# Two load queues, reordered initial loads and a reordered weight preparation in a five-stage audio tower

### Which function is being tuned?

```python
X1 = layernorm(X, g1, b1); Xkv = X1[:, :128]; Xq = X1[:, 128:]      # 128 and 247 tokens
Q = einsum('bqd,hde->bhqe', Xq, Wq) + bq                            # 4 heads
K = einsum('bkd,hde->bhke', Xkv, Wk) + bk
V = einsum('bkd,hde->bhke', Xkv, Wv) + bv
Z = concat_heads(softmax(Q @ K.T / sqrt(128)) @ V) @ Wo + bo + Xq
h = layernorm(Z, g2, b2) @ Wf + bf
h = h + autocorrelation(layernorm(h))          # Wa, ba, Fourier tables
h = h + modulated_experts(layernorm(h))        # stage 3, see below
h = h + self_attention(layernorm(h))
h = h + expert_choice_ffn(layernorm(h))        # Wg, W1, W2

# stage 3 uses the instruction tokens (16 x 128) only through their means
router_gamma = mean(ins @ rmod_w, 0); gam = mean(ins @ gamma_w.T, 0)
bet = einsum('nh,ehd->ed', ins, beta_w) / 16
mod = gam * (xf @ expert_w + expert_b) + bet
```

### What does the change do?

SyncE issues Wk, Wq, Wv, Wo and then the tokens of the first sequences; the remaining big loads are issued between later token loads (steps 2 to 7). ScalarE issues the small vectors, the rows and the small router inputs. The vectors g1, b1, g2, b2, the biases and the expert biases are loaded as 41 rows of 128 and transposed to columns on PE with one transpose, in place of loads that place one element per partition. DVE's evictions of the prepared weights come behind the normalisation of sequences 0 and 1; the router preparation on PE and DVE moves into steps 1 and 2 of stage A. The wait for weights and tables goes from step 0 of stage A to step 0 of stage B; PE waits for the router preparation at step 3.

```diff
-    PREP, MAIN = 16, 17
+    SMALL, ROWS, ROUTE, MAIN = 9, 3, 5, 12
...
+        NCOL = 4 + 3 * H + E + E * FC
+        cols = sb("cols", [D, NCOL + 1])
+        small = sb("small", [NCOL, D])
...
         def _(sp):
-            prep = [(wv, ...), (wo, ...), (wq[:, :, :], ...), (wk, ...),
-                    (cols[:, 0:1], g1.unsqueeze(1)), (cols[:, 1:2], b1.unsqueeze(1)),
...
-            for dst, src in prep:
-                sp.dma_start(dst, src, allow_slow_non_contiguous=True).then_inc(w_prep, 16)
...
-            for dst, src in main:
-                sp.dma_start(dst, src, allow_slow_non_contiguous=True).then_inc(w_main, 16)
-            sp.wait_ge(w_zero, 1)
-            for c in range(C):
-                sp.dma_start(ebz[c * E:(c + 1) * E, c, :], expert_b).then_inc(w_eb, 16)
+            for dst, src in ((wk, Wk.rearrange("h d e -> d h e")), (wq[:, :, :], Wq.rearrange("h d e -> d h e"))):
+                sp.dma_start(dst, src).then_inc(w_qk, 16)
+            for dst, src in ((wv, Wv.rearrange("h d e -> d h e")), (wo, Wo.rearrange("(h e) d -> e h d", h=H))):
+                sp.dma_start(dst, src).then_inc(w_vo, 16)
+
+            def late(t):
+                if t == 2:
+                    for dst, src in ((beta, beta_w.rearrange("e h d -> h e d")),
+                                     (wx[:, :, :], expert_w.rearrange("e l d -> l e d"))):
+                        sp.dma_start(dst, src).then_inc(w_route, 16)
+                if t == 3:
+                    sp.wait_ge(w_zero, 1)
+                    for c in range(C):
+                        sp.dma_start(ebz[c * E:(c + 1) * E, c, :], expert_b).then_inc(w_eb, 16)
+                main = {3: [(wf[:, :], Wf), (wa[:, :], Wa), (wg[:, :], Wg), (gatew[:, :], gate_w)],
+                        4: [(fwd[:, 0, :, :], tab_fwd_cos.rearrange("(c p) f -> p c f", c=C)),
+                            (fwd[:, 1, :, :], tab_fwd_sin.rearrange("(c p) f -> p c f", c=C))],
+                        5: [(inv[:, 0, :], tab_inv_cos), (inv[:, 1, :], tab_inv_sin)],
+                        6: [(w1[:, :, :], W1.rearrange("e d f -> d e f"))],
+                        7: [(w2[:, :, :, :], W2.rearrange("e (c f) d -> f e c d", c=FC))]}
+                for dst, src in main.get(t, ()):
+                    sp.dma_start(dst, src).then_inc(w_main, 16)
 
             def load(t, r):
...
+                if isinstance(t, int):
+                    late(t)
...
         def _(act):
+            at = 0
+            for src in (g1.unsqueeze(0), b1.unsqueeze(0), g2.unsqueeze(0), b2.unsqueeze(0), bq, bk, bv, eb2,
+                        eb1.rearrange("e (c f) -> (e c) f", c=FC)):
+                act.dma_start(small[at:at + src.shape[0], :], src).then_inc(w_small, 16)
+                at += src.shape[0]
+            for dst, src in ((borow, rows(bo, P)), (b1row, rows(b1, P)), (g1row[:, :], rows(g1, P))):
+                act.dma_start(dst, src).then_inc(w_rows, 16)
+            for dst, src in ((insT, ins[0]), (rmod, rmod_w), (gam_w, gamma_w)):
+                act.dma_start(dst, src).then_inc(w_route, 16)
+            for dst, src in ((bfrow[:, :], rows(bf, P)), (barow[:, :], rows(ba, P))):
+                act.dma_start(dst, src).then_inc(w_main, 16)
...
         def _(pool):
-            pool.wait_ge(w_prep, 16 * PREP)
+            pool.wait_ge(w_rows, 16 * ROWS)
...
         def _(pe):
-            pe.wait_ge(c_set, 4)
-            pe.wait_ge(w_prep, 16 * PREP)
-            mm(bank[1][:, 0:1], insT, ninv, start=True, stop=True)
-            tr(bank[2][:, 0:E], gam_w, ident[0:E, 0:E]).then_inc(p_mm, 1)
+            pe.wait_ge(c_set, 3)
+            pe.wait_ge(w_small, 16 * SMALL)
+            tr(bank[1][:, 0:NCOL], small[:, :], ident[0:NCOL, 0:NCOL]).then_inc(p_mm, 1)
             pe.wait_ge(p_af, 4)
+            pe.wait_ge(w_qk, 32)
             for at, raw in ((0, wq), (3, wk), (4, wv)):
+                if raw is wv:
+                    pe.wait_ge(w_vo, 32)
...
+            def means():
+                pe.wait_ge(w_route, 16 * ROUTE)
+                pe.wait_ge(p_tl, 9)
+                mm(bank[1][:, 0:1], insT, ninv, start=True, stop=True)
+                tr(bank[2][:, 0:E], gam_w, ident[0:E, 0:E]).then_inc(p_mm, 1)
+
+            def modulation():
+                pe.wait_ge(p_cp, 2)
...
+                last.then_inc(p_mm, 1)
 
             def phase_a(t, r):
                 if isinstance(t, int) and t == 0:
-                    pe.wait_ge(w_main, 16 * MAIN)
+                    pe.wait_ge(p_tl, 9)
+                if isinstance(t, int) and t == 3:
                     pe.wait_ge(p_cp, 6)
-                    pe.wait_ge(p_tl, 9)
...
+                if isinstance(t, int) and t == 1:
+                    means()
+                if isinstance(t, int) and t == 2:
+                    modulation()
...
             def phase_b(t, r):
+                if isinstance(t, int) and t == 0:
+                    pe.wait_ge(w_main, 16 * MAIN)
...
         def _(dve):
-            dve.wait_ge(w_prep, 16 * PREP)
+            dve.wait_ge(p_mm, 1)
+            v.tensor_copy(cols[:, 0:NCOL], bank[1][:, 0:NCOL]).then_inc(p_col, 1)
...
+            def linear():
...
+            def means():
...
+            def modulation():
...
             def phase_a(t, r):
-                if isinstance(t, int) and t == 0:
-                    dve.wait_ge(w_main, 16 * MAIN)
...
+                if isinstance(t, int) and t == 1:
+                    linear()
+                    means()
+                if isinstance(t, int) and t == 2:
+                    modulation()
```

More of the change, by code:

```diff
@@ L152, in audio_tower @@
         w2 = sb("w2", [D, E, FC, D])
-        cols = sb("cols", [D, 5 + 2 * H])
-        b1col = sb("b1col", [D, E, FC])
-        b2col = sb("b2col", [D, E])
+        NCOL = 4 + 3 * H + E + E * FC
+        cols = sb("cols", [D, NCOL + 1])
+        small = sb("small", [NCOL, D])
+        bvcol = cols[:, 4 + 2 * H:4 + 3 * H]
+        b2col = cols[:, 4 + 3 * H:4 + 3 * H + E]
+        b1col = cols[:, 4 + 3 * H + E:NCOL].rearrange("p (e c) -> p e c", e=E)
         g1row = sb("g1row", [P, D])
@@ L193, in audio_tower @@
         block = ctx.enter_context(nc.Block())
-        w_prep = sem("w_prep")
+        w_qk = sem("w_qk")
+        w_vo = sem("w_vo")
+        w_small = sem("w_small")
+        w_rows = sem("w_rows")
+        w_route = sem("w_route")
+        p_col = sem("p_col")
         w_main = sem("w_main")
@@ L243, in audio_tower @@
         affine = piece(D, D)
-        bvcol = piece(D, H)
         insT = piece(NI, D)
@@ L375, in _ @@
         def _(sp):
-            prep = [(wv, Wv.rearrange("h d e -> d h e")), (wo, Wo.rearrange("(h e) d -> e h d", h=H)),
-                    (wq[:, :, :], Wq.rearrange("h d e -> d h e")), (wk, Wk.rearrange("h d e -> d h e")),
-                    (cols[:, 0:1], g1.unsqueeze(1)), (cols[:, 1:2], b1.unsqueeze(1)),
[L380 to L384, removed]
@@ L478, in phase_a @@
                     wait_apart(pool, a_xn, t + 1, c_set)
-                    if isinstance(t, int) and t == 0:
-                        pool.wait_ge(w_main, 16 * MAIN)
                     nc.gpsimd.tensor_tensor(h[:, t], A_xn[s][0:P, 1:3, :],
@@ L579, in _ @@
             pe.wait_ge(p_tl, 7)
-            pe.wait_ge(p_cp, 2)
             for i in range(H):
@@ L583, in _ @@
             last.then_inc(p_lin, 1)
[L584 to L592, removed]
+            def means():
[5 more added lines that the diff above has]
+                pe.wait_ge(p_cp, 2)
+                mm(bank[5][0:P, 0:E], inswide[:, 0:P], rmod, start=True, stop=True)
+                mm(bank[5][0:C * E, 16:17], gamT.rearrange("p c e -> p (c e)"), insmean, start=True, stop=True)
+                mm(bank[6][:, 0:E], inswide, gamT[:, 0, :], start=True, stop=True)
+                for c in range(C):
+                    for e in range(E):
+                        at = (c * E + e) * C * E
+                        last = mm(bank[7][0:C * E, c * D:(c + 1) * D], inssel[:, at:at + C * E], beta[:, e, :],
+                                  start=(e == 0), stop=(e == E - 1))
+                last.then_inc(p_mm, 1)
             def phase_a(t, r):
                 if isinstance(t, int) and t == 0:
-                    pe.wait_ge(w_main, 16 * MAIN)
+                    pe.wait_ge(p_tl, 9)
+                if isinstance(t, int) and t == 3:
                     pe.wait_ge(p_cp, 6)
-                    pe.wait_ge(p_tl, 9)
                 b = t - 3
@@ L963, in phase_a @@
                     wait(act, a_S, 2 * b - 2)
-                    fn(A_xT[s], bank[0][:, 0:KV + TP], ACT.Identity, bias=ident[:, 0:1], scale=cols[:, 4 + 2 * H:])\
+                    fn(A_xT[s], bank[0][:, 0:KV + TP], ACT.Identity, bias=ident[:, 0:1], scale=cols[:, NCOL:])\
                         .then_inc(a_xT, 1)
@@ L1147, in _ @@
             v = nc.vector
-            dve.wait_ge(w_prep, 16 * PREP)
+            CE = C * E
+            dve.wait_ge(p_mm, 1)
```

(38 more changed lines are left out.)

### What does the profiler show before the change?

How to read it: one execution, slowest core, us unless ns; L and a number is a source line. 1 busy time by engine, 2 the same in 40 slices (tenths; PEclk the granted TensorE clock), 3 DMA queues, 4 the chain that set the end, 5 groups by cost and what they waited for, 6 DMA issues and landing times.

```text
span 1863.6 us, 43841 instructions
## 1 busy us (share of the span) xinstructions
PE 1663.7 (89%) x10854; PEld 1364.1 (73%) x10854; DVE 1469.5 (79%) x5867; ACT 1022.8 (55%) x2690; POOL 1019.3 (55%) x1875
## 2 busy tenths in 40 slices
PE   3999999998888879999999888884499999999997
PEld 2899999998667666555666477773388888888886
DVE  2999999997888858888888889999766666666662
ACT  0655565555677746666666577772354444444441
POOL 1767766775777735555555566662444444444440
PEclk8999999999999989999999999997799999999999
DMA  5111101110000000000000000000000000000000
GB/s 127 36 29 31 30 29 29 31 30 5 1 0 0 0 1 1 0 0 0 0 0 0 1 1 0 0 0 1 1 9 17 18 16 14 16 16 16 14 16 25
DMA packets 55004, 26.19 MB, mean 14 GB/s; under 512 B 8348, under 2 KB 54440, under 8 KB 54952
## 3 DMA queue, kind: packets, MB, share of 16 engines
q1 hardware_dynamic: 54952, 25.58, 5.0%
HBM read 17.48 MB, written 8.09 MB: 14 GB/s over the span
## 4 chain that ended last, share of the span: by engine, by line
PE 71%; DVE 17%; issue 6%; ACT 2%; SPq 2%; POOL 1%; DVEq 1%; DMA 0%; ACTq 0%; POOLq 0%
PE bank L753 6%; PE bank L916 6%; PE bank L606 6%; PE bank L638 6%; PE bank L891 6%; PE bank L765 6%; PE bank L737 4%; PE bank L905 4%; PE bank L883 4%; PE bank L624 3%; PE bank L628 3%; DVE E_xl L1593 3%; PE bank L927 3%; PE bank L648 3%; PE bank L727 2%
## 5 line engine op out<-in xcount | busy, mean ns | idle before, releaser
L555 POOL TENSOR_TENSOR narrow<-E_P,gates 124x488 f32<-124x488 f32 x128 | 125.9, 1005 | 176.6 <-PE bank L927 176.6
L1623 DVE TENSOR_SCALAR wide<-bank,b2col 128x244 f32<-128x244 f32 x128 | 60.5, 473 | 152.8 <-PE bank L891 152.8
L461 POOL TENSOR_TENSOR narrow<-narrow,mhalf 124x2 f32<-124x2 f32 (+1 forms) x192 | 165.3, 861 | 15.0
L1121 ACT ACTIVATE narrow<-bank,b1col 128x244 f32<-128x244 f32 x256 | 104.7, 460 | 116.7 <-PE bank L883 116.7
L1050 ACT ACTIVATE narrow<-bank,narrow 124x128 f32<-124x128 f32 x512 | 138.9, 382 | 38.8 <-PE bank L765 38.8
L459 POOL TENSOR_TENSOR narrow<-narrow,epsilon 124x2 f32<-124x2 f32 (+1 forms) x192 | 63.4, 330 | 156.4 <-DVE narrow L1201 153.7
L638 PEld LDWEIGHTS bank<-wide 128*124 128x124 f32 x1024 | 121.5, 187 | 32.8 <-issue 29.3
L1140 ACT COPY wide<-bank 122x496 f32<-122x496 f32 x128 | 67.2, 575 | 125.0 <-PE bank L927 125.0
L492 POOL TENSOR_TENSOR wide<-wide,narrow 124x512 f32<-124x512 f32 x128 | 130.5, 1041 | 9.4 <-DVE narrow L1253 9.4
L891 PE MATMUL bank<-narrow,w 128*128 128x244 f32 x512 | 129.6, 375 | 2.6 <-DVE wide L1623 2.6
L753 PE MATMUL bank<-wx,narrow 128*124 128x512 f32 x256 | 127.6, 621 | 0.0
(11 more groups left out here) (226 smaller groups left out, 4865.4 us busy)
## 6 DMA issues: line engine op xcount, KB each, us to landing
wide<-in_x_dram SPq DMA_DIRECT2D x64, 64.0 KB
wide<-in_x_dram SPq DMA_DIRECT2D x64, 62.0 KB
out_dram<-h SPq DMA_DIRECT2D x64, 62.0 KB
wide<-in_x_dram SPq DMA_DIRECT2D x64, 61.5 KB
out_dram<-h SPq DMA_DIRECT2D x64, 61.5 KB
w<-in_L_ffn_W_dram SPq DMA_DIRECT2D x1, 1024.0 KB
wide<-in_L_ffn_beta_w_dram SPq DMA_DIRECT2D x1, 512.0 KB
wx<-in_L_ffn_expert_w_dram SPq DMA_DIRECT2D x1, 512.0 KB
```

The costliest lines, as they stand in the source:

```text
L461: nc.gpsimd.tensor_tensor(rstd, ve, mhalf[0:ve.shape[0], 0:ve.shape[1]], ALU.pow).then_inc(r_sem, 1)
L555: nc.gpsimd.tensor_tensor(E_PG[0][:, c], E_P[s][:, c, :, :], gate.unsqueeze(2).broadcast_to([P, E, K]), ALU.mult).then_inc(e_PG, 1)
L1121: fn(E_hm[k][:, f, :], bank[3 + k][:, f * Q4 * K:(f + 1) * Q4 * K], ACT.Gelu, bias=b1col[:, e0 + k, f:f + 1], scale=1.0).then_inc(e_hm, 1)
```

### How fast was the old version?

| | before |
|---|---|
| median of 3 runs | 1869.91 us (1869.84 to 1870.79) |
| the profiled execution's own time | 1865.56 us |
| its span | 1863.6 us |
| mean granted TensorE clock | 0.976 of full speed |
| busy: PE, DVE, ACT, POOL | 89%, 79%, 55%, 55% |
| DMA over the span | 26.19 MB, 14 GB/s |

### What was predicted before the run?

SyncE's issuing was taken to bound the start. Tokens at 8 us, evictions from 16 to 20, normalised tokens to scores 28, router work 34: 14 us won against 48.1, so 1856 us, range 1850.5 to 1861.

### What happened to the run time?

Change in run time: -0.39%.

| | before | after |
|---|---|---|
| median | 1869.73 us (6 runs) | 1861.7 us (1861.25 to 1864.78, 6 runs) |
| ratio, with 95% interval | | 0.9961 (0.9949 to 0.9973) |
| profiled execution's own time | 1865.56 us | 1861.46 us |
| its span | 1863.6 us | 1859.7 us |
| mean granted TensorE clock | 0.976 | 0.974 |

The kernel became 8.0 us faster; the interval of the ratio is 5.0 to 9.5 us. That is little more than half of the forecast 14 us, and just outside the range, whose upper end was 1861 us. The two profiled executions differ by less than the medians, because the one of before was 4.2 us faster than the median of that kernel.

The account below looks back on a forecast made before the run.

Parts of the forecast that it names:

- the forecast 14 us: Start of the kernel: first scores move from 48.1 to 34 us, so 14 us are won.
- the other side: First steps: big loads between token loads starve them, TensorE's clock falls; eats the 14 us and 5 more, 1875 us; slower 0.02.
- where the forecast had 34: Start of the first scores, forecast at 34 us against 48.1 us before, with the router work exposed ahead of them.
- Tokens of two sequences at 8 us: Start: four attention matrices and two sequences land at about 8 us, estimated from the 15.7 us that 16 loads took before.
- Evictions begin at 16 us: VectorE: weight evictions begin at 16 us, after 1 us for the affine matrix and two normalisations of 3.5 us each.
- Evictions take 4 us: Weight evictions: about 4 us remain of at most 8.6, the matmuls being done by then; they end at 20 us.
- From there to the first scores 14 us: From 20 to 34 us: 7.8 us from normalised tokens to scores, then router work, about 4.4 us TensorE, 1.23 plus 0.5 VectorE.
- The lead carries to the end: From the first scores on: TensorE's chain has no gap, so the end moves as much as they do, 14 us.
- The order on VectorE: Rival in the start: evictions behind two normalisations cost time; evictions first would save 2 to 3 us; no chance given.

### Why was the prediction wrong?

The gain came from where it was forecast. Before, SyncE issued 33 loads and two small ones ahead of the first tokens, and two of the 33, which place single elements in the partitions, held it for 6.88 and 3.25 us; the first tokens landed at 37.1 us. After, they are in use at 9.75 us, and the first scores start at 36.88 us and not at 48.08. Moving the first tokens ahead of the later weights, and the wait for these weights to the second stage, with nothing else of the change, brought the first outputs 6.6 us forward; the whole change brings them 9.3 us forward, and the median falls by 8.0 us (interval 5.0 to 9.5).

The step that failed is a term that the forecast's sum didn't have: what TensorE's lower clock costs in the new start. The sum took the weight evictions at 4 us with the matmuls done by then, 14 us from there to the first scores, and nothing that changes behind them. The lower clock was named only for the other side, in case loads between the token loads starved the first steps. That did not happen: from 12.0 to 110 us no load stands in the chain of waits. But TensorE waits in turn for VectorE's evictions (5.6 us), for ScalarE's first transposed tokens behind a table load of 1.28 us (1.8 us), and for the end of the router work (2.0 us). Behind these waits the records show the lower of its two levels, 1.2 GHz: the mean granted clock is 0.82, 0.67 and 0.84 in the three stretches of 10 us from 10 to 40 us. This is the main cause of the shortfall. With extra matmuls in the three gaps the recorded clock was 1.00 in all of them, the first outputs came 4.9 us earlier, 14.1 us ahead of the kernel before, and the median was 1855.79 us (0.9929 of before, interval 0.9913 to 0.9946; the change alone 0.9961, interval 0.9949 to 0.9973).

The Trainium skill says in the page "TensorE: Matmul & The Clock Gate", section "HAM oscillation — how this bites in real kernels", that a TensorE which waits long enough between bursts of matmuls is set back to the lower clock and begins the next burst there. The trace agrees: the first scores took 3.68 us behind such a wait, and 2.01 us with the wait filled.

The length of the wait doesn't settle it in these runs. With the evictions put ahead of the normalisations, the first scores stood behind the same wait of 2.02 us, and took 2.01 us at a granted 1.00. So part of what the change lost to the clock may be a matter of the moment; what decides was not isolated.

Luck also made 14 us come out with the waits filled. The evictions then began at 18.25 us, 2.2 us later than forecast; they took 4.2 us, as forecast; and from there to the first scores it was 11.3 us and not 14. The first scores so started at 33.69 us, where the forecast had 34: two errors of over 2 us cancel.

Term by term, with the change as it is:

- Tokens of two sequences at 8 us: the first are in use at 9.75 us, so the estimate from the earlier 16 loads was 1.8 us short. Those of the second landed at 13.75 us in the run where they end a wait (GpSimd's wait for the row loads moved away).
- Evictions begin at 16 us: 18.0 us. GpSimd waited for three row loads until 12.0 us before it took the first root. But with that wait moved away the first outputs gained only 0.5 us, since the second sequence's tokens held the second normalisation: two waits ended close together, and the price of one is not its length.
- Evictions take 4 us: 6.0 us (18.0 to 24.0). The matmuls were not done by then: the products that make the two combined weight matrices need the evicted weights, so they lay in this stretch, and they ran at the lower level, 2.08 and 1.72 us; at the higher level they took 1.16 and 0.91.
- From there to the first scores 14 us: 12.85 us (24.03 to 36.88), the router work included. This term was too large although it holds work at the lower level (keys and values 1.72 and 1.32 us, 0.90 and 0.86 at the higher one). It was taken in part from a stretch before in which TensorE was at its lower level too: keys and values took 1.71 and 1.51 us there. So here the lower clock was in the sum without being named.
- The lead carries to the end: the first scores were 11.2 us earlier, but 3.68 us long and not 1.75, so only 9.3 us were left. Here the forecast said outright that TensorE's chain would be the same from this point on; it was not, for one piece.

The order on VectorE, two normalisations ahead of the weight evictions, looked like a second loss in the chain. With the evictions put first the first transposes started at 19.4 us and not 24.0, but the router's two large loads, which are issued behind a token load that waits for the first normalisation, then landed at 26.8 us and held TensorE, and the first outputs came 1.5 us later than with the change. So the order as such is not shown to cost anything in this kernel.

The small rest is open in part. The profiled executions differ by 3.9 us at the end, although the lead is 9.3 us at the first outputs. The traces show where it went: at the end of the first stage the same 8 output matmuls, behind the same wait of 1.58 us, took 2.01 us before and 3.67 after, which leaves a lead of 7.6 us; at the end of the third stage the clock in the three stretches of 10 us from 1040 to 1070 us was 1.00, 1.00 and 0.83 before and 0.87, 0.67 and 0.95 after, which leaves 3.6 us. That is one execution of each, and the one before was 4.2 us faster than its kernel's median. Whether such falls at the changes of stage depend on the shift of the start was not tested; the medians, 8.0 us apart, allow the whole 9.3.

### What carries over to other kernels?

When a change replaces one long wait by several short ones, price the matmuls in between at the lower clock level as well as at the higher, and look at the granted clock of the stretch that you build, not only of the one that you remove. A length taken from a trace is a length at the clock that was granted there: note which level it was before you put it into a sum. Load what the first step needs first and let weights of later stages follow between the loads of the loop: here that alone gave 6.6 of the 9.3 us at the first outputs. When one wait is taken away, look for the next one that ends a microsecond earlier, and for loads that are issued behind a wait of their own.

### What did the runs show of the hardware?

Matmuls that nobody reads made the kernel faster: with 35 of them in waits of TensorE the median was 1855.79 us and not 1861.7, and the recorded clock stayed at 1.00 from 10 to 40 us. The same 8 score matmuls took 3.68 us at the lower level and 2.01 us at the higher.

The same wait of TensorE is not always followed by the same level: 8 score matmuls behind a wait of 2.02 us took 3.68 us with the change, and 2.01 us with the evictions put first; 8 output matmuls behind a wait of 1.58 us took 2.01 us before and 3.67 us after.

A load that places single elements in the partitions can hold the queue's engine for long: 8 KB in 2,048 elements held SyncE for 6.88 us and 4 KB in 1,024 for 3.25 us, while the two loads of 1,024 KB just ahead of them took 0.71 and 1.44 us to issue. But the number of elements doesn't set this: with only the order of the loads changed, the same two loads took 1.07 and 0.40 us further on in the queue. Early in the queue 512 elements took 0.43 to 0.51 us, and 128 elements, as the 17th load, 2.80 us. What in the queue's state makes the difference was not isolated. The Trainium skill says in the page "DMA: Bandwidth & Descriptors", section "Rules for kernel authors", that a load whose last dimension isn't contiguous becomes one descriptor per element. The trace agrees: with these vectors, 5,120 elements, loaded as rows the packets under 512 bytes fell by 5,224, from 8,348 to 3,124.
